# Two banks of a cross network's broadcast built earlier, a reordered start, and two more split pairs in the last ten steps

## The diff under test

Banks 2 and 3 of layer 0 (g = 2 and 3) are built at position 0 of a step and no longer at position 2. Block 1 of the samples is gathered in four parts of 12 gathers, before in two of 24, and the gathers are spread anew over the steps. From step 23 on pairs 5 and 9 are P, before N, with their low halves on GpSimd; the split weights grow by these two pairs. For tiles 0 to 2 the places of the transposes, of the banks and of the outputs of layer 0 are given by tables of their own, gathers of step 0 come after its low halves, and tile 0's `left` is loaded by two queues. `idx_base` lies in the memory of `sums0`.

```diff
 KIND = "PNPDPNPDPNDPNPDNP"
-SPLIT = [j for j in range(NP) if KIND[j] != "N"]
+LATE_KIND = "PNPDPPPDPPDPNPDNP"
+LATE_FROM = 23
+def kind(s, j):
+    return (LATE_KIND if s >= LATE_FROM else KIND)[j]
+SPLIT = [j for j in range(NP) if "N" != LATE_KIND[j]]
...
-PARTS = [4, 2, 2, 1]
+PARTS = [4, 4, 2, 1]
...
-PE_RIGHT = {0: (13, 1), 1: (14, 1), 2: (2, 0), 3: (2, 0), 4: (2, 0), 5: (5, 0), 6: (8, 0), 7: (11, 0)}
+PE_RIGHT = {0: (13, 1), 1: (14, 1), 2: (0, 0), 3: (0, 0), 4: (2, 0), 5: (5, 0), 6: (8, 0), 7: (11, 0)}
+START_RIGHT = {0: (0, 3), 1: (0, 5), 2: (0, 5), 3: (0, 5), 4: (1, 4), 5: (1, 6), 6: (1, 9), 7: (1, 11)}
+START_ROWS_2 = (1, 5)
+START_X_2 = (1, 6)
+START_LOW_X_2 = (1, 8)
+START_RELU0 = (1, 2)
+START_LOW_Y = (1, 4)
...
 def gathers_of_step(s):
-    done = [min(len(todo), 8 * x if x <= 6 else 48 + 36 * (x - 6) // 5) for x in (s, s + 1)]
+    done = [min(len(todo), (0, 2)[x] if x < 2 else 12 + 39 * (x - 2) // 5) for x in (s, s + 1)]
...
         def _(sp):
-                for a in range(NA):
+                for a in (0, 2, 4) if t == 0 else range(NA):
+                    put_left(sp, t, a)
...
         def _(pool):
                 for n, j in enumerate(lows):
                     for part, number in todo[len(todo) * n // len(lows):len(todo) * (n + 1) // len(lows)]:
+                        if s:
+                            gather(part, number)
+                    low(s, j)
+                if s == 0:
+                    for part, number in todo:
                         gather(part, number)
-                    low(s, j)
...
         def _(pe):
-                    pe.wait_ge(multiplied, MULT[t - 2, LAST[6]] + 1 if t > 2 else MULT[0, LAST[2]] + 1)
+                    pe.wait_ge(multiplied, MULT[t - 2, LAST[6]] + 1 if t > 2 else MULT[1, LAST[2]] + 1)
...
-                for g, (at, ahead) in PE_RIGHT.items():
-                    if at == j and 1 <= s + ahead <= (TILES - 1 if g < NGX else TILES):
-                        make_right(s + ahead, g)
+                for g in (0, 1, 3, 2, 4, 5, 6, 7):
+                    for t in (s, s + 1):
+                        if 1 <= t <= (TILES - 1 if g < NGX else TILES) and right_place(t, g) == (s, j):
+                            make_right(t, g)
...
         def _(act):
             take_x(0)
             take_x(1)
+            act.wait_ge(x_saved, 16)
+            for a in (1, 3, 5):
+                put_left(act, 0, a)
+            put_mix(act, 0, 2)
```

More of the change, by code:

```diff
@@ L45 @@
 KIND = "PNPDPNPDPNDPNPDNP"
-assert len(KIND) == NP
-SPLIT = [j for j in range(NP) if KIND[j] != "N"]
+LATE_KIND = "PNPDPPPDPPDPNPDNP"
+LATE_FROM = 23
+assert len(KIND) == len(LATE_KIND) == NP
+def kind(s, j):
+    return (LATE_KIND if s >= LATE_FROM else KIND)[j]
+SPLIT = [j for j in range(NP) if "N" != LATE_KIND[j]]
 NATIVE = [j for j in range(NP) if KIND[j] == "N"]
-PLAIN_FIRST = NATIVE + SPLIT
+PLAIN_FIRST = [j for j in NATIVE if j < NP0] + SPLIT
 RING = 6
@@ L74, with right_place, rows_place, x_place @@
 DVE_SUM1 = 9
+START_RIGHT = {0: (0, 3), 1: (0, 5), 2: (0, 5), 3: (0, 5), 4: (1, 4), 5: (1, 6), 6: (1, 9), 7: (1, 11)}
[4 more added lines that the diff above has]
+START_LOW_Y = (1, 4)
+def right_place(t, g):
+    at, ahead = PE_RIGHT[g]
+    return START_RIGHT[g] if t == 1 else (t - ahead, at)
+def rows_place(t):
+    return START_ROWS_2 if t == 2 else (t - 2, PE_ROWS)
+def x_place(t):
+    return START_X_2 if t == 2 else (t - 2, ACT_X)
+def low_x_place(t):
+    return START_LOW_X_2 if t == 2 else (t - 2, DVE_LOW_X)
+def relu0_place(t):
+    return START_RELU0 if t == 0 else (t, ACT_RELU0)
+def low_y_place(t):
+    return START_LOW_Y if t == 0 else (t, DVE_LOW_Y)
 PICK_OF = {0: 0, 1: 1, 2: 2, 3: 3, "mix": 4}
@@ L115, in numbered @@
 def numbered(kinds):
-    some = [x for x in ORDER if KIND[x[1]] in kinds]
+    some = [x for x in ORDER if kind(*x) in kinds]
     return some, {x: n for n, x in enumerate(some)}
@@ L132, in contraction_counts @@
         s, j = divmod(n, NP)
-        if present(s, j) and KIND[j] == "N":
+        if present(s, j) and kind(s, j) == "N":
             counts[s, j] = len(counts) + 1
         s, j = divmod(n - LOW_LAG, NP)
-        if present(s, j) and KIND[j] != "N":
+        if present(s, j) and kind(s, j) != "N":
             counts[s, j] = len(counts) + 1
@@ L163, in build @@
         idx = sb("idx", [P, IDX_AT[-1]], I32)
-        idx_base = sb("idx_base", [P, IDX_AT[-1]], I32)
         grouped = sb("grouped", [P, 2, F // 2, K], F32)
@@ L200, in build @@
         pick_f = sums1[:, 0:NPICK, :]
+        idx_base = sums0[:].rearrange("p t b -> p (t b)")[:, 0:IDX_AT[-1]].bitcast(I32)
         flat = prod[:].rearrange("p r e c -> p (r e c)")
@@ L269, in put_rows, with put_left, put_mix @@
                                 grouped[q * ns:(q + 1) * ns, n % 2, 0:nf, :]).then_inc(rows_in[n], 16)
+        def put_left(queue, t, a):
+            slot = t % LEFTS
+            queue.dma_start(left[:, slot * SLOTS + 1 + a, :],
+                            x_dram[slot, U * a:U * (a + 1), :].unsqueeze(0).broadcast_to([V, U, COLS])) \
+                .then_inc(left_two if a < 2 else left_in, 16)
+        def put_mix(queue, t, b):
+            slot, n = t % LEFTS, U * SHIFTS
+            queue.dma_start(left[n * b:n * (b + 1), slot * SLOTS + MIX, :],
+                            x_dram[slot, V * b + U:V * (b + 1), :].unsqueeze(1).broadcast_to([U, SHIFTS, COLS])) \
+                .then_inc(left_in, 16)
         @block.sync
@@ L273, in _ @@
             sp.dma_start(idx[:], ids).then_inc(ids_in, 16)
-            sp.dma_start(idx_base[:], bases).then_inc(ids_in, 16)
+            sp.dma_start(idx_base, bases).then_inc(ids_in, 16)
             sp.dma_start(dense_in[:], dense.rearrange("(m p) d -> p m d", p=P)).then_inc(dense_inn, 16)
@@ L307, in _ @@
                     sp.wait_ge(left_in, 16 * LEFT_DMAS * t)
-                for a in range(NA):
[L309 to L316, removed]
+                for a in (0, 2, 4) if t == 0 else range(NA):
+                    put_left(sp, t, a)
+                for b in (0, 1) if t == 0 else range(NBX):
+                    put_mix(sp, t, b)
             sp.wait_ge(transposed, TILES)
@@ L362, in _ @@
             for s in range(TILES + 1):
-                lows = [j for j in range(NP) if KIND[j] == "P" and present(s, j)]
+                lows = [j for j in range(NP) if kind(s, j) == "P" and present(s, j)]
                 todo = gathers_of_step(s)
@@ L396, in make_right @@
                     pe.wait_ge(x_lo, s + 1)
-                    if bank == ROWS_BANK:
-                        pe.wait_ge(x_stored, min(s + 2, TILES))
+                    if bank == ROWS_BANK and s != 1:
                         pe.wait_ge(x_lo, min(s + 2, TILES))
@@ L406, in make_right @@
                     pe.wait_ge(y_lo, s)
+                    if bank == ROWS_BANK and s == 1:
+                        pe.wait_ge(x_lo, 3)
                     if s < TILES:
@@ L448, in contract_low @@
                 n, w = SPLIT_NO[s, j], SPLIT.index(j)
-                if KIND[j] == "D":
+                if kind(s, j) == "D":
                     pe.wait_ge(lo_by_dve, D_NO[s, j] + 1)
@@ L475, in _ @@
                 s, j = divmod(n, NP)
-                if j == PE_ROWS and s + 2 < TILES:
-                    transpose(s + 2)
-                for g, (at, ahead) in PE_RIGHT.items():
-                    if at == j and 1 <= s + ahead <= (TILES - 1 if g < NGX else TILES):
-                        make_right(s + ahead, g)
+                for t in (s + 1, s + 2):
+                    if 2 <= t < TILES and rows_place(t) == (s, j):
+                        transpose(t)
+                for g in (0, 1, 3, 2, 4, 5, 6, 7):
+                    for t in (s, s + 1):
+                        if 1 <= t <= (TILES - 1 if g < NGX else TILES) and right_place(t, g) == (s, j):
+                            make_right(t, g)
                 if present(s, j):
-                    if KIND[j] == "N":
+                    if kind(s, j) == "N":
                         contract_plain(s, j)
@@ L514, in _ @@
             dve.wait_ge(ids_in, 32)
-            nc.vector.tensor_tensor(idx[:], idx[:], idx_base[:], ALU.add).then_inc(idx_ready, 1)
+            nc.vector.tensor_tensor(idx[:], idx[:], idx_base, ALU.add).then_inc(idx_ready, 1)
             nc.vector.memset(xs[:].bitcast(F32), 0.0).then_inc(padded, 1)
@@ L609, in multiply @@
                     old = IN_RING[n - RING]
-                    if KIND[old[1]] == "P":
+                    if kind(*old) == "P":
                         dve.wait_ge(lo_by_pool, P_NO[old] + 1)
@@ L629, in _ @@
                     multiply(s, j)
-                if present(*divmod(n - DVE_LATE, NP)) and KIND[(n - DVE_LATE) % NP] == "D":
+                if present(*divmod(n - DVE_LATE, NP)) and kind(*divmod(n - DVE_LATE, NP)) == "D":
                     low(*divmod(n - DVE_LATE, NP))
@@ L639, in _ @@
                     finish((s - 3) // 2, 1)
[L640 to L643, removed]
```

(24 more changed lines are left out.)

## The computation

```python
e = stack([tbl_f[ids[:, f]] for f in range(48)], axis=1)          # (512, 48, 32)
x0 = xk = transpose(e, (0, 2, 1))                                  # (512, 32, 48)
for i, (W, b) in enumerate(((W0, b0), (W1, b1))):
    cross = einsum('bkf,bkg->bkfg', x0, xk).reshape(512, 32, -1)   # 48*48, then 48*64 products
    z = relu(einsum('bkc,cd->bkd', cross, W) + b)                  # 128 channels
    xk, direct = split(z, 2, axis=2) if i == 0 else (None, z)
    results.append(direct)
z = concatenate(results, axis=2).sum(axis=1)                       # sum over the 32 k
h = relu(concatenate([z, dense_ctx], axis=1) @ W_top1 + b_top1)
y = relu(h @ W_top2 + b_top2) @ W_top3
```

## The kernel as it stood

| | before |
|---|---|
| time, median of 3 | 1004.53 us (1003.11 to 1005.78) |
| the profiled execution | 1005.47 us, span 1003.6 us |
| granted TensorE clock, mean | 0.99 |
| TensorE busy | 941.4 us (94%) |
| VectorE busy | 870.6 us (87%) |
| GpSimd busy | 801.8 us (80%) |
| ScalarE busy | 556.4 us (55%) |
| busy in 300 to 500 us: TensorE, VectorE, GpSimd | 198.30, 186.58, 182.43 us |
| busy in 740 to 940 us: TensorE, VectorE, GpSimd | 196.87, 186.55, 133.95 us |

### One profiled run, no edit

One profiled execution on the slowest core, in us unless ns is written; L12 is line 12 of the kernel. 1 busy time (PEld: TensorE's weight loads), 2 busy tenths in 40 slices (PEclk: granted clock), 3 DMA queues, 4 the chain that ended last, 5 costly groups with the idle time before them and its releaser, 6 DMA issues. The chain is left out here.

```text
span 1003.6 us, 10454 instructions
## 1 busy us (share of the span) xinstructions
PE 941.4 (94%) x3528; PEld 624.1 (62%) x3528; DVE 870.6 (87%) x790; ACT 556.4 (55%) x586; POOL 801.8 (80%) x455
## 2 busy tenths in 40 slices
PE   0569999999999999999999999998999999999988
PEld 0346666666666666666666666665666666666654
DVE  4358999989999999999999999998899999999981
ACT  1245555665565565656656565555656555555532
POOL 7868999998989998988989999986666766666751
PEclk9979999999999999999999999999999999999999
DMA  4643213343332333353212523331222322213000
GB/s 146 170 91 86 53 46 80 82 97 81 80 74 48 67 76 81 81 97 82 71 40 60 93 80 82 81 81 22 62 74 78 76 77 77 48 49 89 1 0 7
DMA packets 62119, 71.95 MB, mean 72 GB/s; under 512 B 27810, under 2 KB 31138, under 8 KB 61811
## 3 DMA queue, kind: packets, MB, share of 16 engines
q1 hardware_dynamic: 55122, 68.03, 27.8%
q0 software_dynamic: 6144, 3.16, 1.9%
q10 hardware_dynamic: 800, 0.10, 0.1%
HBM read 65.74 MB, written 3.15 MB: 69 GB/s over the span
## 5 line engine op out<-in xcount | busy, mean ns | idle before, releaser
L349 POOL TENSOR_TENSOR prod_lo<-prod,prod_hi 128x1024 fp32r<-128x1024 f32 x256 | 613.7, 2400 | 143.5 <-ACT prod_hi L672 140.1
L614 DVE TENSOR_TENSOR prod<-right,left 128x1024 f32<-128x1024 f32 x416 | 490.3, 1217 | 71.2 <-PE right L412 60.5
L672 ACT CAST prod_hi<-prod 128x1024 fp32r<-128x1024 f32 x256 | 268.6, 1049 | 277.8 <-DVE prod L614 273.7
L443 PE MATMUL acc<-prod_hi,w_hi 128*128 128x512 f32 x768 | 314.3, 409 | 19.4 <-ACT prod_hi L672 18.9
L432 PE MATMUL acc<-prod,w_full 128*128 128x512 f32 x640 | 304.5, 599 | 3.5 <-DVE prod L614 3.5
L454 PE MATMUL acc<-prod_lo,w_hi 128*128 128x512 f32 x768 | 303.7, 477 | 4.2 <-POOL prod_lo L349 4.0
L444 PE MATMUL acc<-prod_hi,w_lo 128*128 128x512 f32 x768 | 303.5, 395 | 0.0
L454 PEld LDWEIGHTS acc<-prod_lo,w_hi 128*128 128x128 f32 x768 | 144.9, 189 | 100.8 <-issue 74.6
L443 PEld LDWEIGHTS acc<-prod_hi,w_hi 128*128 128x128 f32 x768 | 145.2, 189 | 87.5 <-ACT prod_hi L672 41.4
L432 PEld LDWEIGHTS acc<-prod,w_full 128*128 128x128 f32 x640 | 122.0, 191 | 96.0 <-issue 78.3
L672 ACT CAST prod_hi<-pprod 128x1024 fp32r<-128x1024 f32 x128 | 129.9, 1015 | 70.9 <-DVE pprod L605 66.0
(11 more groups left out here) (49 smaller groups left out, 284.3 us busy)
## 6 DMA issues: line engine op xcount, KB each, us to landing
left<-x_dram SPq DMA_DIRECT2D x192, 256.0 KB, 3.6
left<-x_dram SPq DMA_DIRECT2D x96, 80.0 KB
x_dram<-x_full SPq DMA_DIRECT2D x32, 96.0 KB
grouped<-in_tables,idx POOLq DMA_INDIRECT x144, 2.4
prod<-in_w_split SPq DMA_DIRECT2D x2, 1024.0 KB, 6.9
rows<-grouped SPq DMA_DIRECT2D x8, 192.0 KB, 6.3
rows<-in_tables,idx POOLq DMA_INDIRECT x48
rows<-grouped SPq DMA_DIRECT2D x14, 48.0 KB, 4.1
```

What stands on the lines that cost most here:

```text
L349: nc.gpsimd.tensor_tensor(prod_lo[:, n % SPLIT_RING], prod[:, RING_NO[s, j] % RING], prod_hi[:, n % SPLIT_RING].bitcast(F32), ALU.subtract) \
L443: nc.tensor.matmul(acc, w_hi[:, 2 * w + e, :], hi, start=(j in (0, NP0) and e == 0), stop=False)
L614: nc.vector.tensor_tensor(prod[:, n % RING], r, two, ALU.mult).then_inc(multiplied, 1)
L672: nc.scalar.copy(prod_hi[:, n % SPLIT_RING], src).then_inc(hi_ready, 1)
```

## Expected

The prediction took VectorE to set the 29.03 us step, with GpSimd limiting the gain in steps 2 to 22. Its terms: 1004.5 - 15 - 15 - 7 + 16 = 983 us, between 966 and 998 us.

## Measured

Change in run time: +0.67%.

| | before | after |
|---|---|---|
| median | 1005.15 us (1003.11 to 1005.93, 4 runs) | 1012.04 us (1011.46 to 1012.46, 4 runs) |
| ratio to before, 95% interval | | 1.0067 (1.0054 to 1.0079) |
| span of the profiled execution | 1003.6 us | 1010.4 us |
| TensorE, VectorE, GpSimd busy | 941.4, 870.6, 801.8 us | 927.6, 870.7, 847.9 us |

The changed kernel is 0.7% slower. TensorE has 14 us less to do, VectorE the same, GpSimd 46 us more. The page of the kernel after, its groups of instructions and DMA issues, answers to the earlier trace rows: a low half and a gather cost what they did (2400 and 984 ns), there are 20 more low halves, and more copies of 48 KB.

The account below looks back on a forecast made before the run.

Parts of the forecast that it names:

- That stall: Steps 9 and 8: gathers wait for a buffer copied out behind tile 11's loads; about 13 us lost, 3 more in step 8.
- the other side of the sum: The forecast gains: 15 us in steps 2 to 22, 15 us from step 23 on, about 7 us at the reordered start.
- The start: Reordered first steps: VectorE goes on with tile 1 without waiting for tile 0's outputs, about 7 us gained.
- Banks 2 and 3 at position 0: In each step: building these banks earlier takes up to 1.7 us of VectorE's wait off the path, not all kept.
- GpSimd in steps 2 to 22: Eight low halves and 7.8 gathers make 28.0 us; steps fall only to about 28.3 us, 15 us gained.
- The split pairs from step 23 on: Two plain pairs become six short matmuls each, some 0.35 us less TensorE time per pair; about 27.5 us a step, 15 us gained.
- My strongest way to slower: GpSimd, full in steps 2 to 22, holds TensorE; steps stay 29 us, stalls cost over 30 us: 1010 us; chance of slower 0.06.

## Looking back

### Why the prediction was wrong

**The main cause.** The kernel got slower because GpSimd waits twice, 17.5 and 2.9 us, for a gather buffer, since block 1 is now gathered in four parts. A part's buffer comes free only when the sync queue copies it out, and that copy stands behind a whole tile's loads. In the trace these loads wait for that tile's x, which is made and stored at the end of a step; from 255 to 345 us the sync queue's own waits are:

```profile
SPq L354 <- ACT x_full L722: 62.4, 3, 21.1
SPq L316 <- DMA x_dram<-x_full: 4.5, 3, 1.5
```

Everything behind the gather in GpSimd's order stood still, and TensorE 14.5 us with it. With the copies one tile earlier the changed kernel took 991.9 us and not 1012.0, 20.1 us less. With nothing but the four parts and their gather schedule, the kernel before took 1021.1 us, 16 us more than without them.

**That stall was forecast, and sized at 16 us.** The step, the part and the reason were right. The waits were 20.4 us in the trace and 20.1 us in the kernel's time. The forecast counted from VectorE's last product of the step, about 12 us to the gather; the trace has 15.5 us (319.6 to 335.1), because the loads stand behind the store of x.

**What failed is the other side of the sum**, 37 us of forecast gain, of which the runs show 13. The stores of x in the trace of the changed kernel with earlier copies divide it. Steps 2 to 21 gave 3 us, where 15 were forecast for steps 2 to 22. Step 22 gave 5, since it is the stalled step of the kernel before, 32.7 us, which is gone. The seven steps behind it gave 3.3 us in place of 1.5 each. The start gave none of its 7 us that can be told from the scatter.

**Banks 2 and 3 at position 0: the right mechanism.** The prediction held that VectorE sets the step and that its one wait per step, 1.7 us, would come off the path. Done alone in the kernel before, the move gave 23.6 us (981.7 us), and steps without gathers went from 28.74 to 27.55 us. Two sizes were off. The step before was put at 29.03 us, a mean over 26 steps that held the first ones and one stalled step of 32.7 us; the plain step was 28.74. And 0.55 us of VectorE's wait remain, one pair later, where the next bank is built at position 2. The prediction had no term for TensorE's own work, which is some 27.4 us in a step without gathers (an estimate from the starts of its matmuls, 0.23 us apart) and fills that step once the wait is gone. That 27.55 us lie so near the 27.5 that were forecast for the last ten steps is in part luck: that figure counted the saving by two more split pairs, which these steps did not have, and no limit by TensorE.

**GpSimd in steps 2 to 22: mis-sized, 15 us forecast, about 3 us there.** The forecast, from eight low halves and 7.8 gathers on GpSimd, was 28.3 us a step. Measured: 28.54 us behind the long stall. The step follows the number of gathers. The stores of x in the trace of the changed kernel, in pairs and threes one step apart:

```profile
203.65 0.31 SPq L354 DMA_DIRECT2D x_dram<-x_full  x1
...
232.62 0.31 SPq L354 DMA_DIRECT2D x_dram<-x_full  x1
...
260.83 0.31 SPq L354 DMA_DIRECT2D x_dram<-x_full  x1
...
510.40 0.31 SPq L354 DMA_DIRECT2D x_dram<-x_full  x1
...
538.99 0.31 SPq L354 DMA_DIRECT2D x_dram<-x_full  x1
...
566.77 0.31 SPq L354 DMA_DIRECT2D x_dram<-x_full  x1
```

Steps with eight gathers take 28.97 us (203.65 to 232.62) and later 28.59 (510.40 to 538.99); those with seven take 28.21 and 27.78 us. The earlier steps are longer by 0.4 us; there a tile is transposed by sixteen short matmuls, because its block comes in four parts, and later by eight, 1.1 against 0.7 us. GpSimd's wait near the start of such a step, for a high half that ScalarE makes behind its copies of x, is longer by about as much:

```profile
205.13 2.40 POOL L399 TENSOR_TENSOR prod_lo<-prod,prod_hi 128x1024 fp32r<-128x1024 f32 x1 [0.76 <-ACT prod_hi L731]
...
511.88 2.40 POOL L399 TENSOR_TENSOR prod_lo<-prod,prod_hi 128x1024 fp32r<-128x1024 f32 x1 [0.25 <-ACT prod_hi L731]
```

With the bank move alone, where block 1 still came in two parts, a step of block 1 with eight gathers took 28.58 us already (between stores at 312.78 and 341.36 us). So the 0.4 us go with the four parts and not with the place in the kernel; no run changed the transposes by themselves. The spread of 7.8 gathers a step, needed to end before step 23, is mostly steps of eight; the old spread of 7.2 is mostly steps of seven, and with it the bank move alone gave 28.02 us a step. So by the traces the new spread took back most of what the banks gave in these steps; it was not run apart from the four parts. A sum of busy times and gaps (28.0 us for 7.8 gathers) is a floor: a round of a gather and a low half takes 3.53 us, eight of them 28.3, and to them comes the wait of 0.25 to 0.8 us.

A low half on GpSimd took 2.40 us here, and the same subtraction on VectorE, with one operand in PSUM, 1.21 us, a ratio of 2.0. The Trainium skill, page "GPSIMD Engine Reference", section "3.1 Elementwise — side-by-side cycle accounting", has a measured ratio of 1.96 for an fp32 tensor-tensor addition with N = 2048; the trace agrees.

**The split pairs from step 23 on: the wrong sign.** They were to save some 0.35 us of TensorE each. With the copies one tile earlier, taking them back made the kernel 5.1 us faster (986.8 against 991.9 us), and the mean step fell from 28.38 to 27.55 us. TensorE did have less to do with the pairs (163.5 against 165.2 us busy in six steps), but it waits for high halves. Pair 9 now needs one, and the 2.6 us that ScalarE spends on the outputs of layer 0 fall between two high halves with no plain pair for TensorE to work on meanwhile. Every second step pays, 29.1 us against 27.6: the one in which VectorE sums layer 0's outputs (1.22 us) ahead of pair 7, so that ScalarE comes to all this later. That the sum decides between the two is read from the trace alone. VectorE pays at the next bank and at the next x: 5.4 and 2.8 us in six steps, against 3.2 us for the bank and none worth a line for x without the pairs. GpSimd is not it: TensorE waited only 1.5 us for its low halves in those six steps. Putting ScalarE's outputs one pair later, with the pairs kept split, made it 13 us slower (1005.1 against 991.9 us). So the place of ScalarE's outputs in its order matters, but no order was found in which these pairs gain.

**The start: 7 us forecast, none measured.** The prediction held that VectorE would go on with tile 1 without waiting for tile 0's outputs. The same point, the store of tile 3, comes at 88.4 us after and 88.5 us before. It scatters: with the same reordered start it came at 86.7 to 89.2 us in three other kernels, and with the old one, beside one other change, at 85.3 and 85.4 us in two, so that a gain of 7 us is ruled out and a small one or a loss is not. VectorE's timeline of the changed kernel shows where it went:

```profile
53.56 2.35 DVE L671 TENSOR_TENSOR prod<-right,left 128x1024 f32<-128x1024 f32 x2 [2.27 <-DMA left<-x_dram]
...
59.50 0.68 DVE L607 TENSOR_TENSOR ys<-acc,ys 64x512 fp32r<-64x512 f32 x1 [1.33 <-ACT acc L746]
68.44 1.22 DVE L671 TENSOR_TENSOR prod<-right,left 128x1024 f32<-128x1024 f32 x1 [8.26 <-PE right L467]
```

VectorE goes on with tile 1 early, as forecast (its first pair at 59.65 us before), and then waits 8.26 us for layer 1's first bank. TensorE can begin the step only when tile 0's outputs have left the one accumulator, at 60.28 us against 62.09 before. And the new table of places builds that bank at position 4 of this step and no longer at position 2: at 68.01 us, 7.7 us after TensorE begins, against 67.71, 5.6 us after. VectorE is at layer 1 at 68.44 us, against 67.97 before.

**The sum by the runs.** Banks 23.6 us faster; the rest without the stalls and the split pairs, which is start, spread and parts, 5.1 us slower (986.8 - 981.7); split pairs 5.1 us slower; stalls 20.1 us slower. Together 6.7 us slower, of 6.9 measured. These are the steps of one chain of kernels, so they add up by construction, and another order could price them otherwise; the first 5.1 us stand between runs that scatter by as much (978.7 to 983.5 and 983.4 to 988.6 us). My strongest way to slower was a GpSimd that is full in steps 2 to 22, holds them at 29 us and makes the stalls cost over 30 us, 1010 us in all. It had nearly the right time, in the main by luck. GpSimd does set the steps with eight gathers, at 28.5 to 29.0 us, but that is about the 28.74 us of before, and the stalls cost 20 us; the rest is gains that were not there.

### What to carry to other kernels

Before gathers move to earlier steps, follow each buffer to the copy that frees it, and through everything that stands ahead of that copy in its queue; a wait inside an in-order engine costs all that stands behind it. Size a gain from a plain step, not from a mean that holds a start and a stall, and add up the own work of every engine and not only of the one that seems to set the step, and once the first limit falls, ask of each engine what its latency and not only its busy time allows. Less work on the engine that is full can be a loss when it adds a link that another engine serves late.

### What the runs showed of the hardware that was not expected

After TensorE's 14.5 us of idling, which ended at 338.48 us, its split matmuls started 0.43 us apart (339.50, 339.93, 340.35 us) and from 342.66 us on again 0.23 us apart: at first the lower of its two clocks, 1.2 GHz, then the higher, 2.4 GHz. The granted clock between 300 and 400 us was 0.93 of full speed. The step lost 16.5 us (45.53 against 29.00), 2.0 us more than TensorE's wait. The slow start accounts for nearly all of the 2.0: ten matmuls from 338.48 to 342.66 us took 4.18 us, and at 0.23 us each they take 2.3 (an estimate).
